# Gated cross-attention and quantised FFN: queries read from PSUM, first keys by one-hot matmuls, fetches paced anew

### What does this kernel compute?

```
x (4,1024,256)   ctx (4,77,256)   seg (4,1024) in 0..127   all f32, seg int32
x = x + tanh(g_xattn) * attn(layernorm(x), ctx, seg)
x = x + tanh(g_ffn)   * ffn(layernorm(x))

attn: q = xn @ Wq.T;  k, v = split(ctx @ Wkv.T);  16 heads of 16
      each token looks at keys clip(seg - o, 0, 76), o = 0..3; masked where seg - o < 0
      softmax over these 4 (scale 1/4), weighted sum of the 4 values, @ Wo.T
ffn:  W_in, W_out rounded to 8 bits per column/row, activations to 16 bits by the maximum
      of the whole tensor; gelu(x_q @ W_in + b_in), quantised again, @ W_out + b_out
```

### What was edited?

- Queries of pairs 2 to 15 stay in PSUM, in two half banks in turn, and VectorE's product reads them there; the first 1/std goes into the scale of the exponential instead (one exponential a tile). Pairs 0 and 1 have their queries in SBUF, unscaled.
- For the first four tiles the keys do not come from the fetch: segments are transposed on TensorE, VectorE builds one-hot matrices (`onehots`), and four matmuls a tile put the keys into PSUM (`gather_k`). The fetch still brings these tiles' values.
- Loads are reordered: `wo_ld` early, x of batch 1 right after the first table, x of batches 2 and 3, `wout_ld` and `win_ld` after given fetches; the fetch of pair i+1 stands behind the weighting of pair i-2 in GpSimd's program.
- GpSimd adds the two halves of the four weighted values of each pair's first tile; `sum_o` then needs two terms instead of four for that tile and takes it last.
- Second statistics of ten pairs instead of four are on ScalarE; first statistics are spread one pair of tiles a step (`FIRST1`). The matrices and PSUM areas around these move accordingly.

```diff
-        LN2_ACT = (3, 4, 10, 12)
+        LN2_ACT = (1, 2, 3, 4, 5, 7, 9, 10, 11, 12)
-        WITH_FIRST = {3: 2, 7: 3}
+        WITH_FIRST = {5: 2, 9: 3}
...
             store_table(0)
-            sp.wait_ge(*fetched(0))
-            sp.dma_start(wo_ld[:], w_o.rearrange("(c p) d -> p c d", p=P)).then_inc(s_wo, 16)
             load_x(1)
-            sp.wait_ge(*fetched(3))
             store_table(1)
-            sp.dma_start(win_ld[:], w_in.rearrange("(c p) f -> p c f", p=P)).then_inc(s_win, 16)
+            sp.wait_ge(*fetched(5))
             load_x(2)
             store_table(2)
-            sp.wait_ge(*fetched(6))
+            sp.wait_ge(*fetched(7))
             sp.dma_start(wout_ld[:], w_out.rearrange("(c p) d -> p c d", p=P)).then_inc(s_wout, 16)
+            sp.wait_ge(*fetched(9))
+            sp.dma_start(win_ld[:], w_in.rearrange("(c p) f -> p c f", p=P)).then_inc(s_win, 16)
+            store_table(3)
+            sp.wait_ge(*fetched(11))
             load_x(3)
-            store_table(3)
...
@@ weigh_pair (GpSimd)
                                    .broadcast_to([P, nt * KW, H, HD]), ALU.mult).then_inc(s_pv, 1)
+                if nt == 2:
+                    pool.wait_ge(s_pv, u + 1)
+                    pool.tensor_tensor(kv[:, at, 0:2, 1, :], kv[:, at, 0:2, 1, :], kv[:, at, 2:4, 1, :],
+                                       ALU.add).then_inc(s_half, 1)
@@ step (GpSimd)
-                if i < NP:
-                    fetch(i)
                 if 2 <= i < NP + 2:
                     weigh_pair(i - 2, k)
+                if i + 1 < NP:
+                    fetch(i + 1)
@@ exp (ScalarE)
-                act.activation(sc[k], sc[k], ACT.Exp, scale=SCALE).then_inc(s_exp, 1)
+                for t in range(2):
+                    n = 2 * u + t - b * TB
+                    ins = act.activation(sc[k][:, t], sc[k][:, t], ACT.Exp, scale=inv[:, n:n + 1])
+                ins.then_inc(s_exp, 1)
@@ step (ScalarE)
-                if on(0):
-                    evac_q(i, k)
...
-            FIRST1 = {2: 1, 3: 3, 4: 4, 5: 6, 6: 7, 7: 8, 9: 9, 10: 10, 11: 11}
-            SECOND1 = {2: 2, 4: 5, 11: 12}
+            FIRST1 = {i: i - 1 for i in range(2, 14)}
@@ sum_o (TensorE)
-                for t in range(2):
+                for t in (1, 0):
+                    halved = t == 0 and u < NP - 1
+                    if halved:
+                        pe.wait_ge(s_half, u + 1)
+                    offs = KW // 2 if halved else KW
...
+            def gather_k(n):
...
+                for off in range(KW):
+                    mm = pe.matmul(ps_k[:, off * D:(off + 1) * D], onehot[:, off, n * P:(n + 1) * P], kvrow[0:U, 0, 0:D],
+                                   start=True, stop=True)
+                mm.then_inc(s_kp, 1)
@@ qk (VectorE)
-                dve.wait_ge(s_q, u + 1)
-                dve.wait_ge(*fetched(n))
-                dve.tensor_tensor(prod[t][:], kv[:, n % NS, :, 0, :],
-                                  q[k][:, t, :].unsqueeze(1).broadcast_to([P, KW, D]), ALU.mult).then_inc(s_prod, 1)
+                if u < 2:
+                    dve.wait_ge(s_q, u + 1)
+                    dve.wait_ge(s_kp, n + 1)
+                    keys, query = ps_k[:].rearrange("p (o d) -> p o d", o=KW), q[u][:, t, :]
+                else:
+                    dve.wait_ge(s_qp, u + 1)
+                    dve.wait_ge(*fetched(n))
+                    keys, query = kv[:, n % NS, :, 0, :], ps_qs[k][:, t * D:(t + 1) * D]
+                dve.tensor_tensor(prod[t][:], keys, query.unsqueeze(1).broadcast_to([P, KW, D]), ALU.mult).then_inc(s_prod, 1)
```

More of the change, by code:

```diff
@@ L38, in flamingo_kernel @@
     KW = 4
+    U = LKV + 2 * (KW - 1)
     KR = 96
@@ L122, in pair @@
             return [a_r.put(f"{name}{i}", shape, dt) for i in range(2)]
-        xT, q = pair("xT", [P, C, 2 * P]), pair("q", [P, 2, D])
+        xT = pair("xT", [P, C, 2 * P])
         prod = pair("prod", [P, KW, D])
@@ L137, in flamingo_kernel @@
         wq_sum, wq_mean = a_r.put("wq_sum", [P, C], F32), a_r.put("wq_mean", [P, C], F32)
-        ctxT = pre2_r.put("ctxT", [P, C, NB * KR], F32)
+        ctxT = pre2_r.put("ctxT", [P, C, NB * U], F32)
         wkv_at = (pre2_r.at + 31) // 32 * 32
@@ L142, in flamingo_kernel @@
         wkv_ld = pre_r.put("wkv_ld", [P, 2 * C, D], F32)
-        ctx_ld = pre_r.put("ctx_ld", [KR, NB, D], F32)
+        ctx_ld = pre_r.put("ctx_ld", [U, NB, D], F32)
         kvrow = pre_r.put("kvrow", [KR, NB, 2 * D], F32)
         wq_ld = pre_r.put("wq_ld", [P, C, D], F32)
+        onehot = pre_r.put("onehot", [U, KW, 4 * P], F32)
+        q = [pre_r.put(f"q{i}", [P, 2, D], F32) for i in range(2)]
         wo_ld = pre2_r.put("wo_ld", [P, C, D], F32)
@@ L157, in flamingo_kernel @@
         row = keep_r.put("row", [P, NT], I32)
+        jo = keep_r.put("jo", [U, KW], F32)
         kv_rows = [nc.dram_tensor(f"kv_rows{b}", (TS, KW * 2 * D), F32, kind="Internal").ap() for b in range(NB)]
@@ L176, in flamingo_kernel @@
         ps_x, ps_kv = bank01[:, 0:512], bank01[:, 512:1024]
-        ps_o, ps_wo = bank23[:, 0:512], bank23[:, 512:1024]
+        ps_o, ps_k = bank23[:, 0:512], bank23
         ps_t, ps_q = bank45[:, 0:512], bank45[:, 512:1024]
+        ps_qs = [ps_q, bank23[:, 512:1024]]
         ps_w, ps_y = bank67[:, 0:512], bank67[:, 512:1024]
+        seg_ps = ps_y.bitcast(F16)[0:U, :]
         sc = [bank67[:, k * 2 * KW * H:(k + 1) * 2 * KW * H].rearrange("p (t o h) -> p t o h", t=2, o=KW) for k in range(2)]
@@ L187, in flamingo_kernel @@
         s_small, s_gate = sem("bin_loaded"), sem("gates_bout_loaded")
-        s_ident0, s_ident = sem("ident_zeroed"), sem("ident_ready")
+        s_ident0, s_ident, s_jo = sem("ident_zeroed"), sem("ident_ready"), sem("jo_ready")
+        s_kvzero = sem("kv_rows_zeroed")
         s_const = sem("consts_ready")
@@ L208, in flamingo_kernel @@
         s_sum1, s_nmean1, s_ssq1 = sem("x_sums"), sem("x_minus_means"), sem("x_square_sums")
+        s_segp, s_oh, s_kp = sem("segments_in_psum"), sem("onehot_ready"), sem("k_in_psum")
         s_segc, s_row = sem("segments_clamped"), sem("table_rows_ready")
@@ L217, in flamingo_kernel @@
         s_exp, s_ssum, s_srec, s_p = sem("exp_ready"), sem("exp_sum"), sem("exp_sum_inv"), sem("probs_ready")
-        s_pv = sem("pv_products")
+        s_pv, s_half = sem("pv_products"), sem("pv_half_sums")
         s_oTp, s_oT, s_yp, s_x1 = sem("oT_in_psum"), sem("oT_ready"), sem("attn_out_in_psum"), sem("x1_ready")
@@ L268, in flamingo_kernel @@
         ON_ACT = (3, FC - 1)
-        BIN_AT = NB * KR
+        BIN_AT = NB * U
         def fetched(n):
@@ L289, in edges_at @@
         def edges_at(t):
-            return bass.AP(tensor=t, offset=0, ap=[[KR * KW * 2 * D, 2], [2 * D, 3 * KW], [1, 2 * D]])
+            return bass.AP(tensor=t, offset=0, ap=[[2 * D, 3 * KW], [KR * KW * 2 * D, 2], [1, 2 * D]])
         block = ctx.enter_context(nc.Block())
@@ L301, in _ @@
             sp.dma_start(xres[:, TB // 2:TB, :], x_d[0, :, TB // 2:TB, :]).then_inc(s_x[0], 16)
+            sp.dma_start(wo_ld[:], w_o.rearrange("(c p) d -> p c d", p=P)).then_inc(s_wo, 16)
             for b in range(NB):
@@ L314, in load_x @@
                 sp.dma_start(xres[:, TB * b:TB * (b + 1), :], x_d[b]).then_inc(s_x[b], 16)
+            sp.wait_ge(s_edges, 16 * NB)
+            sp.wait_ge(s_kvzero, 1)
             store_table(0)
[L317 to L318 removed]
             load_x(1)
[L320 removed]
             store_table(1)
[L322 removed]
+            sp.wait_ge(*fetched(5))
             load_x(2)
             store_table(2)
[L325 removed]
+            sp.wait_ge(*fetched(7))
             sp.dma_start(wout_ld[:], w_out.rearrange("(c p) d -> p c d", p=P)).then_inc(s_wout, 16)
+            sp.wait_ge(*fetched(9))
+            sp.dma_start(win_ld[:], w_in.rearrange("(c p) f -> p c f", p=P)).then_inc(s_win, 16)
+            store_table(3)
+            sp.wait_ge(*fetched(11))
             load_x(3)
[L328 removed]
             for g in range(NG - 1):
@@ L345, in _ @@
             pool.memset(ones[:], 1.0).then_inc(s_const, 1)
-            pool.memset(consts[:, 0:TB], LN_EPS).then_inc(s_const, 1)
+            pool.memset(consts[:, 0:1], LN_EPS).then_inc(s_const, 1)
+            pool.memset(consts[:, 1:2], LN_EPS / SCALE ** 2).then_inc(s_const, 1)
             pool.memset(consts[:, TB:2 * TB + 2], -0.5).then_inc(s_const, 1)
@@ L354, in _ @@
             pool.memset(peak_wout[:], AMAX_FLOOR).then_inc(s_const, 1)
+            pool.iota(jo[:], pattern=[[1, KW]], base=1 - KW, channel_multiplier=1,
+                      allow_small_or_imprecise_dtypes=True).then_inc(s_jo, 1)
+            pool.wait_ge(s_jo, 1)
+            pool.memset(kvrow[64:KR, :, :], 0.0).then_inc(s_kvzero, 1)
             def inv_std1(n, at):
                 if n < 2:
-                    pool.wait_ge(s_mv1, 2 * n + 2)
-                    pool.tensor_tensor(ve1[:, at], mv1[:, at, 1], consts[:, 0:at.stop - at.start], ALU.add).then_inc(s_ve1, 1)
```

(147 more changed lines are left out.)

5 lines of the change are left out of this document (1 added, 4 removed).

### What does the profiler show before the change?

One profiled execution on the slowest core, in us unless ns is written; L12 is line 12 of the kernel. 1 busy time (PEld: TensorE's weight loads), 2 busy tenths in 40 slices (PEclk: granted clock), 3 DMA queues, 4 the chain that ended last, 5 costly groups with the idle time before them and its releaser, 6 DMA issues.

```text
span 349.1 us, 5925 instructions
## 1 busy us (share of the span) xinstructions
PE 288.9 (83%) x1894; PEld 231.2 (66%) x1894; DVE 287.7 (82%) x503; ACT 221.0 (63%) x476; POOL 140.1 (40%) x97
## 2 busy tenths in 40 slices
PE   5940768879939969787969989899999989999993
PEld 4720547569829858687858889644444468888882
DVE  1216099979999999999999963889999879999993
ACT  1520265736664757741655454799889969999990
POOL 1054084695676855676654530022432500110000
PEclk9995699989987989998989999999999999999999
DMA  7259979998456463566273000011122100345535
GB/s 236 70 178 390 385 224 398 363 337 278 171 188 242 143 244 120 219 241 240 84 251 149 2 2 0 2 61 60 63 82 99 60 0 2 60 65 79 97 62 120
DMA packets 13044, 52.93 MB, mean 152 GB/s; under 512 B 1870, under 2 KB 4438, under 8 KB 8534
## 3 DMA queue, kind: packets, MB, share of 16 engines
q0 software_dynamic: 5616, 37.23, 33.1%
q1 hardware_dynamic: 5919, 14.67, 11.6%
q10 hardware_dynamic: 1487, 0.76, 0.7%
HBM read 41.64 MB, written 11.21 MB: 151 GB/s over the span
## 4 chain that ended last, share of the span: by engine, by line
PE 41%; DVE 38%; DMA 11%; issue 5%; POOL 2%; ACT 2%; ACTq 0%; DVEq 0%; SPq 0%; POOLq 0%
PE bank L1047 16%; PE bank L1014 15%; DVE prod L1120 15%; DVE bank L1126 7%; DMA xres<-in_x_dram 4%; DMA kv<-kv_rows,row 4%; PE bank L836 4%; DVE xres L1172 3%; PE bank L844 2%; DVE xmax L1178 2%; DMA ctx_ld<-in_ctx_dram 2%; DVE bn L1090 1%; DVE srec L1150 1%; DMA kv_rows<-kvrow 1%; PE bank L788 1%
## 5 line engine op out<-in xcount | busy, mean ns | idle before, releaser
L1120 DVE TENSOR_TENSOR prod<-kv,q 128x1024 f32<-128x1024 f32 x32 | 66.3, 2071 | 11.4 <-DMA kv<-kv_rows,row 11.4
L836 PE MATMUL bank<-ident,kv 128*128 128x128 f32 x512 | 67.6, 296 | 7.9 <-POOL kv L400 6.9
L836 PEld LDWEIGHTS bank<-ident,kv 128*128 128x128 f32 x512 | 66.0, 212 | 10.3 <-POOL kv L400 9.0
L400 POOL TENSOR_TENSOR kv<-kv,pr 128x2048 f32<-128x2048 f32 (+1 forms) x16 | 58.0, 3626 | 32.1 <-DVE pr L1156 32.0
L732 ACT ACTIVATE hidden<-bank,bin__58,zscale 128x512 f32 x64 | 49.3, 778 | 4.9 <-issue 1.2
L1014 PE MATMUL bank<-xhi,win 128*128 128x512 f16 x128 | 48.5, 379 | 0.3 <-DVE xhi L1353 0.3
L1014 PE MATMUL bank<-xlo,win 128*128 128x512 f16 x128 | 48.5, 379 | 0.1
L1427 DVE SCALAR_TENSOR_TENSOR hlo<-hq,rel_wout,hhi 128x512 f16<-128x512 int16 x64 | 45.7, 746 | 0.0
L389 POOL DMA_INDIRECT kv<-kv_rows,row x32 | 37.5, 1171 | 10.7 <-issue 6.5
L1371 DVE TENSOR_REDUCE hmax<-hidden (+1 forms) x31 | 36.8, 1215 | 5.5 <-ACT hidden L732 5.2
L450 ACT ACTIVATE oT<-bank 128x512 f32<-128x512 f32 x16 | 9.5, 594 | 47.3 <-PE bank L836 47.3
(11 more groups left out here) (150 smaller groups left out, 448.2 us busy)
## 6 DMA issues: line engine op xcount, KB each, us to landing
out_dram<-xres SPq DMA_DIRECT2D x7, 512.0 KB, 2.6
out_dram<-y POOLq DMA_DIRECT2D x7, 512.0 KB, 5.5
kv_rows<-kvrow SPq DMA_DIRECT2D x4, 768.0 KB, 5.4
xres<-in_x_dram SPq DMA_DIRECT2D x3, 1024.0 KB, 11.9
xres<-in_x_dram SPq DMA_DIRECT2D x2, 512.0 KB, 7.0
win_ld<-in_L_ffn_W_in_dram SPq DMA_DIRECT2D x1, 1024.0 KB, 8.4
wout_ld<-in_L_ffn_W_out_dram SPq DMA_DIRECT2D x1, 1024.0 KB, 7.2
wkv_ld<-in_L_xattn_Wkv_dram SPq DMA_DIRECT2D x1, 512.0 KB, 5.0
```

Of the source, the lines that this page charges most:

```text
L400: pool.tensor_tensor(v4, v4, pr[k][:, 0:nt].rearrange("p t o h -> p (t o) h").unsqueeze(3) .broadcast_to([P, nt * KW, H, HD]), ALU.mult).t ...
L836: mm = pe.matmul(dst[:, c * 2 * P + t * P:c * 2 * P + (t + 1) * P], kv[:, (2 * u + t) % NS, off, 1, c * P:(c + 1) * P], ident[:], start=(o ...
L1120: dve.tensor_tensor(prod[t][:], kv[:, n % NS, :, 0, :], q[k][:, t, :].unsqueeze(1).broadcast_to([P, KW, D]), ALU.mult).then_inc(s_prod, 1)
```

### What were the times without the change?

| | before |
|---|---|
| time, median of 3 runs | 350.2 us (349.58 to 357.11) |
| profiled execution: its time / span | 350.9 us / 349.1 us |
| busy PE / DVE / ACT / POOL | 288.9 / 287.7 / 221.0 / 140.1 us |
| chain that ended last | PE 41%, DVE 38%, DMA 11%, issue 5% |
| product of query and keys (`qk`) | 32 times, 66.3 us, mean 2071 ns |
| its shortest, median and longest | 1214, 1224, 4426 ns |
| GpSimd's weighting of values | 16 times, 58.0 us, mean 3626 ns |
| identity matmuls of `sum_o` | 512, 67.6 us, mean 296 ns |

### Did it help?

Run time went down by 9.2%.

The changed kernel takes 317.9 us (316.70 to 318.62), against 350.0 us before: ratio 0.9083, 95% interval 0.9047 to 0.9119. The profiled execution's span falls from 349.1 to 315.4 us. Ratios leave out runs in a slower state of the chip, such as the 357.1 us of the kernel before, and the 322.4 us of the last experiment is the median without one such run of 326.4 us.

What follows compares the result with a forecast made beforehand. VectorE was taken to bound the attention loop (9.86 of 10 us busy), TensorE close behind. Loop 16 us plus start 13 us gave 350 - 29 = 321 us, range 309 to 335 in 8 of 10 cases.

Steps and rivals of the forecast that it cites:

- The main cause: Attention loop: with the query read from PSUM, VectorE's product is no longer held up, saving about 1.45 us a pair.
- The loop's size: Attention loop: a pair falls from about 10.8 us to 9.3, over eleven steps 16 us.
- The start: Before the loop's steady part: first products skip the table and fetch, x's second batch comes earlier; 13 us of 20 counted.
- the second statistics: Attention loop: six more pairs' second statistics go from VectorE to ScalarE, at least four 0.49 us passes per moved pair.
- GpSimd's half sum "within its idle time": Attention loop: GpSimd's added half sum takes about 1 us a pair, fitting within GpSimd's idle time.
- The rest: After the attention loop: nothing changes.
- the other side: Slower case: ScalarE waits for later x, GpSimd's sum delays fetches; 12 us a pair, start gives nothing, about 363 us; slower 0.04.
- the large term: Attention loop: the saving of 16 us over eleven steps, with the blocked product's 1.45 us a pair in it.

Runs made afterwards that it cites:

- the last experiment: Changed kernel with the keys of the first four tiles taken from the fetched slots again, one-hot matmuls still run but unread: 322.4 us, ratio 0.9235.

### Why was the prediction right in its sum, and where its steps failed?

**The main cause: VectorE's product of query and keys no longer waits for GpSimd.** Before, both operands lay in SBUF, and the product that started while GpSimd weighed values ended only 1.1 us after GpSimd did: 2.67 us instead of 1.22 in a typical step. The prediction read this from the timeline, said that with the query in PSUM the product would run free, and that a pair would fall from 10.8 to 9.3 us. The products now take 1.21 us beside a running weighting, and a pair takes 9.4 us. Two kernels that both copy the queries to SBUF and differ only in whether the product reads the PSUM or the copy took 316.8 and 339.8 us; with the copy read, the loop was about as slow as before the change (119.98 us for eleven pairs, 118.66 before). This one operand is worth 22.9 us, of the 32 that were won, with all other parts of the change in place.

The Trainium skill, page "SBUF — State Buffer", section "Who interferes with whom", says that a VectorE instruction with two SBUF inputs contends with a GpSimd instruction that reads SBUF, that one with at most one SBUF input doesn't (outside some faster modes), and that whichever was issued first keeps the port while the other stands. By that rule the reduction between, with one SBUF operand, should not be held, and the trace agrees: 1.22 us inside a weighting. It also agrees on the order: a GpSimd sum of 1.27 us that was issued while such a product ran took 2.13.

**The loop's size: right in the mean, partly by luck.** The prediction had every pair at about 9.3 us. The trace has two kinds of steps: undisturbed ones, in which VectorE is busy nearly throughout, and late ones, in which it waits. In the loop's second half, three undisturbed steps of 10.35 us fell to 8.23; with six pairs' second layer-norm statistics put back on VectorE the same steps take 8.89. So 1.46 us are left for the product, just what it became shorter by in such a step, and 0.66 come from the statistics. VectorE was busy 8.06 of 8.23 us, as the prediction's 8 a pair; TensorE, forecast at about 8.5, was busy 6.70 in the same step and did not set the pace, for a step in which it was full was as long. Three late steps of 11.3 to 11.6 us, which the prediction did not have, brought the mean of the eleven back up to 9.4.

**The start: the cause was right, the size too small, and two parts share it.** The prediction counted 13 us, from the first products' wait for their fetch and from x's second batch, behind whose load the first exponentials stood. Of the 11.4 us that it read as the first products' wait, 1.9 stood before pair 4's, so 9.5 were theirs. Measured, pair 4's first product came 15.4 us earlier. With the load of x's second batch put back behind the first fetch alone, the kernel took 325.2 us instead of 317.9 and pair 4 began 7.9 us later; with the first keys alone taken from the fetch again, 322.4 us and 6.0 us later.

**A step that held in part: the second statistics.** The prediction let VectorE gain from six more pairs' statistics on ScalarE. With those six put back on VectorE the kernel took 316.7 us, no more than the changed kernel's 317.9. In its trace the undisturbed steps concerned are 0.66 us longer each, but the three late steps 0.5 to 0.7 us shorter, so the loop as a whole is 1.7 us longer. A start that happened to be 2.4 us earlier hides this in the times. What VectorE was relieved of was partly lost again where it waited for GpSimd.

**A step that failed: GpSimd's half sum "within its idle time".** The prediction gave this sum of the weighted values' two halves no cost. It read the idle time from one stretch of the kernel before, where GpSimd was busy 4.86 of 10 us; over eleven pairs it was busy 7.0 of 10.8 us a pair. After the change it is busy 8.0 of 9.4, and its program in order, weighting, half sum, fetch, scale, sets when fetches start and when the exponential gets its scale (the first 1/std). Without the half sum (1.27 us a pair) the kernel took 312.0 us, 5.9 us less; 5.05 of them show in the loop's trace: 2.3 where the chain runs through GpSimd and the fetch for pair 6, and 1.35 at each of the two steps in which the exponential waits for its scale. Undisturbed steps of the second half took the same 8.23 and 8.89 us with and without it, so the matmuls that it saves TensorE bought nothing there.

**The rest and the other side.** That nothing after the loop would change was nearly so; 2.7 us were won there, the last pair's product and one shorter sum. The way to a slower kernel that the prediction named, fetches delayed by GpSimd's sum and ScalarE waiting for x, came true in its first half only, at about 2.3 us, and did not reach the gain. So the large term's cause was right, but that 318 us came so close to the forecast 321 is in part luck: the undisturbed steps and the start gained more than forecast, and the late steps took part of it back. Taken one at a time, the parts (22.9, 7.3 and 4.5 us lost without them, 5.9 won) come to about 29 of the 32 us. The new order of fetch and weighting, the spread first statistics and the other moved loads were not taken out singly, and what they are worth stays open.

### What carries over to other kernels?

When an instruction's time is a multiple of its shortest, look at what another engine ran beside it: here an operand left in PSUM, which also saved a copy, freed VectorE, and the product was no slower for it. Read an engine's idle time over the whole loop and from the kernel as it will be: once the engine that set the pace is relieved, the "idle" helper may be next, and work given to it stands ahead of every transfer that it issues. Then take each part of a mixed change out by itself; the half sum of this one cost 5.9 us inside a gain of 32. And look at the steps, not only at their mean: here most steps were faster than forecast, and a few late ones hid it.

### What was not expected of the hardware?

A product of 1024 elements per partition with its query in PSUM took 1.21 us, no more than the 1.22 us of two operands in SBUF undisturbed. The hold between VectorE and GpSimd showed in both directions: beside a product with both operands in SBUF, GpSimd's sum of two halves took 2.13 us instead of 1.27. And GpSimd's power function is dear for so little data: 2.00 us for ten elements per partition, more than its sum of 512 elements takes, and the exponential waited for it.
